# Attention scores and shifts on two halves of TensorE's rows, from two fp32r parts, with the value product inside each step

## The chip, the cores and the metric

The kernel runs on one core of a Trainium2 chip. The metric is the time of one execution in microseconds (us); less is better. A core has TensorE (PE), VectorE (DVE), ScalarE (ACT), GpSimd (POOL), and SyncE (SP), which here only issues DMAs. Each runs its own instruction stream in order, and they wait for each other on semaphores.

## What is computed

```python
x = x + xattn(layernorm(x), ctx, ctx)      # x, ctx: (32, 128, 512)
x = x + ffn(layernorm(x), w_router, w_fc, w_proj)

def xattn(q, k, v):                        # 8 heads, per batch (d = 16) x (m = 512)
    qk = einsum("bdm,bdn->bmn", qh, kh) / sqrt(16)
    return einsum("bmn,bcn->bcm", softmax(qk), vh)

def ffn(x, ...):                           # 2 experts, hidden 2048; one expert per token
    a = square(leaky(einsum("nd,ehd->enh", x, w_fc)))     # h, or 0.5 h if negative
    return einsum("enh,edh->end", a, w_proj) at the chosen expert * its weight
```

## The kernel before

It has two stages. The first, of which all changed parts are, makes the attention of all 32 batches and sorts the resulting rows by expert into `sorted_rows`, with an indirect DMA of POOL. Beside that it splits the expert weights into two fp32r parts, one block of `w_fc` and one of `w_proj` per iteration. The second stage runs the experts over the 33 sorted tiles, once for each half of the hidden dimension.

**The stacks.** Precision beyond bf16 comes from splitting. Keys (the context) and queries (layernormed x) are split in three bf16 parts each by ACT and POOL (`kparts`, `qparts`, `krest`, `qrest`). Six products of parts are needed, so six DMAs each copy a part below the other in `kst` and `qst`: 6 x 16 = 96 partitions (`KR`), one column block per head. A matmul of 96 rows then gives a head's score. `RING` = 3 batches have their stacks at a time.

**Scores and shifts.** The softmax needs the maximum of each row. A *score* (L756) is 128 queries x 512 keys of one head; DVE takes its maximum (L975). When all 32 maxima of a batch are there, PE transposes them (L827), DVE splits the negated values into `cparts` (L1048, L1050), POOL rounds the second (L562), and two DMAs put them into `qst` as rows 96 and 97, where `kst` holds ones (L353). A *shift* (L770) is the product transposed, keys x queries, over 98 rows, so with the maximum already subtracted. ACT takes the exp of it (L611) into `probs`. The *product* (L784) multiplies `probs` by the values and a column of ones, in four heads side by side in columns of the array, and adds up over four steps in `o_bank`.

**The pipeline.** Each engine's stream is `iterations(eng, step)` over `it` from -3 to 32. Iteration `it` has 8 steps `s`. In step `s` PE issues four pairs of a shift (for batch `it`, from the next quad on) and a score (for batches `it + 1` and `it + 2`), then transposes for ACT (`more_for_scalar`: weight blocks at s = 1 and 3, context at s = 5, two counts at s = 6), then the product of quad `s`, then transposes for DVE (`more_for_vector`: output halves at s = 0 and 6, `o_norm` at s = 2, maxima at s = 4). Scores and DVE's transposes go through four PSUM banks in the order `V_ORDER`, shifts and ACT's through three in `A_ORDER`; a bank is written again once `v_read` or `a_read` says that it was read. The product waits for the exps of the step before. ACT between its exps moves `o_bank` out (L686), copies and rounds weights (L670, L679), splits keys and queries and normalises x (L654). DVE normalises the output (L964, L966), adds the residual (L1035, needs `x_res`, and that the scatter of the one buffer `row` is done), and takes two sets of statistics and the experts' difference (L1014). SP's queue in an iteration: the key stack, `x_res`, the query stack, a weight block stored and loaded, the two shift rows, the other weight block, context and x of batch `it + 4`.

## Time and profile before

| | |
|---|---|
| median of 3 runs | 1829.12 us (1823.63 to 1830.5) |
| the profiled execution | 1821.12 us, span 1819.3 us |
| mean granted clock of TensorE, share of full speed | 0.981 |
| busy: PE, DVE, ACT, POOL | 1696.4, 1122.4, 1026.9, 445.8 us |
| DMA | 212.81 MB, 179556 packets |

The span runs from the first to the last instruction. PE counts matmuls, PEld weight loads, which overlap them. A busy time is the union of instructions; single ones can overlap, so the distance from start to start is shorter than the mean duration.

### The profile page before, as it was taken

The numbers are of one execution on the slowest core, as the hardware profiler recorded it, in microseconds if no ns is written. First come the engines' busy times: TensorE is split into PE (matmuls) and PEld (weight loads), VectorE is DVE, ScalarE is ACT, GpSimd is POOL, SyncE is SP. The second block draws the span as 40 slices with busy tenths as digits, with TensorE's granted clock in tenths as the row PEclk, the third lists the DMA queues.
The fourth block names the chain that finished last, engine by engine and source line by source line (L and its number), as shares of the span: only waits on it lengthen the run. The fifth ranks groups of instructions, "written<-read, shape, count | busy, mean of one in ns | idle before, by whom it ended". The sixth has DMA issues, their size and how long they took to land.

```text
span 1819.3 us, 39097 instructions
## 1 busy us (share of the span) xinstructions
PE 1696.4 (93%) x8920; PEld 995.9 (55%) x8921; DVE 1122.4 (62%) x2308; ACT 1026.9 (56%) x1970; POOL 445.8 (25%) x846
## 2 busy tenths in 40 slices
PE   3999999999999999999967999999998999999997
PEld 1333333333333333333316888888887888888885
DVE  7898888888888888888712434334343334344332
ACT  2788887888888888888752333333333333333332
POOL 3344444444444444444230000000000000000000
PEclk8899999999999999999988999999999999999999
DMA  7667768677677786776657211111116412112121
GB/s 126 116 150 150 164 146 153 147 148 152 137 158 152 144 165 143 145 169 147 176 182 278 79 35 46 36 45 46 35 46 236 163 53 69 56 59 69 52 69 35
DMA packets 179556, 212.81 MB, mean 117 GB/s; under 512 B 17408, under 2 KB 132096, under 8 KB 177984
## 3 DMA queue, kind: packets, MB, share of 16 engines
q1 hardware_dynamic: 174240, 195.23, 46.2%
q0 software_dynamic: 5280, 17.11, 2.8%
q8 instruction: 21, 0.34, 0.1%
q14 instruction: 15, 0.12, 0.0%
HBM read 102.11 MB, written 59.57 MB: 89 GB/s over the span
## 4 chain that ended last, share of the span: by engine, by line
PE 57%; DMA 13%; issue 10%; SPq 8%; ACT 5%; POOL 5%; DVE 2%; POOLq 0%; ACTq 0%; DVEq 0%
PE v_bank L877 21%; PE o_bank L926 20%; DMA sorted_rows<-row,slot 6%; DMA qst<-qparts 5%; PE a_bank L745 4%; PE o_bank L784 3%; PE v_bank L756 3%; PE a_bank L770 3%; SPq L331 3%; ACT probs L611 2%; SPq L344 2%; PE v_bank L745 2%; POOL w_lo L504 1%; POOL qrest L569 1%; DMA x_res<-in_x 1%
## 5 line engine op out<-in xcount | busy, mean ns | idle before, releaser
L611 ACT ACTIVATE probs<-a_bank 128x512 f32<-128x512 f32 x1024 | 531.0, 604 | 107.5 <-PE a_bank L770 107.2
L756 PE MATMUL v_bank<-kst,qst 96*128 (+1 forms) x1024 | 396.8, 391 | 66.7 <-DMA qst<-qparts 37.4
L926 PE MATMUL o_bank<-down_sb,act_t 128*128 x1584 | 412.1, 402 | 2.1 <-issue 2.1
L877 PE MATMUL v_bank<-up_sb,f_lnt 128*128 x1584 | 401.8, 402 | 4.0 <-issue 2.1
L770 PE MATMUL a_bank<-qst,kst 98*128 (+1 forms) x1024 | 389.6, 384 | 5.4 <-ACT probs L611 5.2
L877 PEld LDWEIGHTS v_bank<-up_sb,f_lnt 128*128 128x128 f32 x1584 | 294.1, 190 | 75.1 <-issue 9.2
L975 DVE TENSOR_REDUCE max_head<-v_bank 128x1 f32<-128x512 f32 x512 | 318.4, 679 | 25.7 <-PE v_bank L756 25.5
L975 DVE TENSOR_REDUCE maxes<-v_bank 128x1 f32<-128x512 f32 x512 | 326.7, 679 | 2.6 <-PE v_bank L756 2.4
L926 PEld LDWEIGHTS o_bank<-down_sb,act_t 128*128 128x128 f32 x1584 | 287.8, 188 | 63.2 <-issue 3.0
L784 PE MATMUL o_bank<-probs,vt 128*32 128x512 f32 x2048 | 275.1, 609 | 0.0
L1098 DVE TENSOR_TENSOR leaky<-v_bank,half_h 128x512 f32<-128x512 f32 x132 | 91.4, 692 | 253.8 <-ACT half_h L719 253.8
L594 POOL DMA_INDIRECT out<-y_out,y_token x33 | 32.5, 984 | 824.8 <-DVE y_token L1131 824.8
L770 PEld LDWEIGHTS a_bank<-qst,kst 98*128 (+1 forms) x1024 | 99.8, 98 | 245.1 <-issue 145.5
L719 ACT ACTIVATE half_h<-v_bank 128x512 f32<-128x512 f32 x132 | 79.0, 598 | 252.4 <-PE v_bank L877 252.4
L756 PEld LDWEIGHTS v_bank<-kst,qst 96*128 (+1 forms) x1024 | 100.4, 99 | 189.9 <-issue 82.9
L712 ACT ACTIVATE act_t<-a_bank 128x512 fp32r<-128x512 f32 x132 | 78.9, 598 | 184.5 <-PE o_bank L926 111.7
L1104 DVE TENSOR_TENSOR act_t<-a_bank,act_t 128x512 fp32r<-128x512 f32 x132 | 90.0, 682 | 73.7 <-ACT act_t L712 73.7
L726 ACT ACTIVATE act<-leaky 128x512 f32<-128x512 f32 x132 | 83.5, 633 | 76.6 <-DVE leaky L1098 76.6
L745 PE MATMUL a_bank<-ident,act 128*128 128x128 f32 x528 | 79.2, 272 | 7.5 <-ACT act L726 7.5
L504 POOL TENSOR_TENSOR w_lo<-w_raw,w_hi 128x512 fp32r<-128x512 f32 x64 | 83.0, 1298 | 1.7 <-ACT w_hi L679 1.7
L745 PEld LDWEIGHTS a_bank<-ident,act 128*128 128x128 f32 x528 | 65.6, 141 | 27.1 <-ACT act L726 9.4
L542 POOL TENSOR_TENSOR krest<-c_in,kparts 128x512 f32<-128x512 f32 x32 | 36.8, 1151 | 162.2 <-ACT kparts L643 162.2
(100 smaller groups left out, 1334.0 us busy)
## 6 DMA issues: line engine op xcount, KB each, us to landing
kst<-kparts SPq DMA_DIRECT2D x192, 128.0 KB
qst<-qparts SPq DMA_DIRECT2D x192, 128.0 KB, 6.9
rows_in<-sorted_rows SPq DMA_DIRECT2D x66, 258.0 KB, 2.8
down_sb<-down_t SPq DMA_DIRECT2D x8, 2048.0 KB, 12.6
partial<-y_out SPq DMA_DIRECT2D x33, 256.0 KB, 2.9
part_in<-partial SPq DMA_DIRECT2D x33, 256.0 KB, 3.4
c_in<-in_ctx SPq DMA_DIRECT2D x32, 256.0 KB, 5.2
x_in<-in_x SPq DMA_DIRECT2D x32, 256.0 KB, 6.0
```

What stands on the lines that cost most here:

```text
L504: pool.tensor_tensor(w_lo[w][:, :, :], w_raw[w][:, :, :], w_hi[w][:, :, :].bitcast(F32), ALU.subtract).then_inc(w_split[w], 1)
L611: nc.scalar.activation(probs[:, q % 4, hh, :], a_slot(it, s, hh)[0][:, :], ACT.Exp, scale=SCALE).then_inc(a_read, 1)
L726: nc.scalar.activation(act[:, hs % 2, :], leaky[:, hs % 2, :], ACT.Square).then_inc(act_done, 1)
L745: last = nc.tensor.transpose(dst[:, k * P:(k + 1) * P], src[:, k * P:(k + 1) * P], ident[:, :])
L756: nc.tensor.matmul(bank[:, :], qst[0:KR, b % RING, h, j * P:(j + 1) * P], kst[0:KR, b % RING, h, :], start=True, stop=True).then_inc(v_fil ...
L770: nc.tensor.matmul(bank[:, :], kst[0:KR + 2, b % RING, h, c * P:(c + 1) * P], qst[0:KR + 2, b % RING, h, :], start=True, stop=True).then_i ...
L784: last = nc.tensor.matmul(o_bank[32 * hh:32 * hh + 32, :], vt[:, g * GH + hh, c, :], probs[:, q % 4, hh, :], start=(c == 0), stop=(c == NC ...
L877: last = nc.tensor.matmul(h_bank[hs % 2][:, :], f_lnt[:, a, k, :], up_sb[:, expert, w, k, hs * 512:(hs + 1) * 512], start=(k == 0 and (a, ...
L926: last = nc.tensor.matmul(y_bank[:, :], act_t[:, a, k, :], down_sb[:, place, w, k, :], start=(k == 0 and (a, w) == PRODUCTS[0]), stop=(k = ...
L975: nc.vector.reduce_max(dst[:, h * NCH + j:h * NCH + j + 1], v_slot(it, s, j)[0][:, :], AX.X).then_inc(v_read, 1)
L1098: nc.vector.tensor_tensor(leaky[:, hs % 2, :], h_bank[hs % 2][:, :], half_h[:, hs % 2, :], ALU.max).then_inc(leaky_done, 1)
L1104: nc.vector.tensor_tensor(act_t[:, LO, 4 * hs:4 * hs + 4, :], at_bank[hs % 2][:, :].rearrange("p (k n) -> p k n", k=4), act_t[:, HI, 4 * h ...
```

## The change

- Keys and queries are split in two fp32r parts in place of three bf16 ones: one rounding by ACT, one subtraction by POOL each. Three products of parts (high x high, low x high, high x low) take the place of six.
- A head needs 16 x 4 = 64 rows: three for the parts and the fourth for the shift, zeros otherwise. Even heads lie on partitions 0 to 63, odd ones on 64 to 127. The stack is filled by three DMAs of rows 2 KB long, and for queries one more that puts zeros in the four partitions for shift rows. A score or shift is a matmul on 64 rows. In pair j the shift uses the lower half for even j, and the score the other.
- `kst` is filled with ones once at the start by DVE, `qst` with zeros by POOL. Each shift row DMA writes two partitions; POOL's cast of the second goes.
- The product of step `s` is issued ahead of the third pair of step `s`, not after the fourth.
- `row` and `maxes` get `RING` buffers; `max_head` and its copy go. Queries are stacked right behind keys, x is loaded earlier in SP's order, context behind the shift rows, the input statistics are taken at step 0, and ACT's x and queries at steps 1 and 3, the second weight rounding at step 5.
- The two parts of a weight block lie in one tile and are stored by one DMA. The loop holds three iterations in its body.

Core of the diff (of POOL's, ACT's and DVE's step only the new lines; what is left out renames semaphores or adapts indices):

```diff
-    SPLIT = 6
-    KR = SPLIT * DH
+    SPLIT = 3
+    HALF = P // 2
+    RPE = 4
+    PLACES = P // RPE
...
-    K_PART = [0, 1, 0, 1, 2, 0]
-    Q_PART = [0, 0, 1, 1, 0, 2]
+    K_PART = [0, 1, 0]
+    Q_PART = [0, 0, 1]
...
-        kst = sb("kst", [P, RING, H, M], BF16)
-        qst = sb("qst", [P, RING, H, M], BF16)
+        kst = sb("kst", [P, RING, GH, M], F32R)
+        qst = sb("qst", [P, RING, GH, M], F32R)
...
+        kparts = sb("kparts", [P, 2, M], F32R)
+        qparts = sb("qparts", [P, 2, M], F32R)
...
+        vt = sb("vt", [P, NG, 2 * NCH, 2, 2 * DH], F32)
+        vt_next = sb("vt_next", [P, RING, M], F32)
+        maxes = sb("maxes", [P, RING, H * NCH], F32)
+        cparts = sb("cparts", [H * NCH, 2, P], F32R)
...
-        row = sb("row", [P, ROW], F32)
+        row = sb("row", [P, RING, ROW], F32)
...
-        def score_head(it, s):
-
-            return (it + 1, s + LEAD) if s < H - LEAD else (it + 2, s + LEAD - H)
+            first = RING + 2
+            end = first + (NB - 4 - first) // RING * RING
+            for it in range(-3, first):
+                emit(it, it % RING)
+            with eng.Fori(first, end, RING) as n:
+                for k in range(RING):
+                    emit(n + k, (first + k) % RING)
+            for it in range(end, NB + 1):
+                emit(it, it % RING)
+
+        def score_unit(it, s, j):
+
+            u = 2 * s + j // 2
+            return (it + 1, u + H) if u < H else (it + 2, u - H)
+
+        def score_slot(r, s):
+
+            return (r + 1) % RING if s < LEAD else (r + 2) % RING
...
-                wait(sp, krest_done, b)
-                wait(sp, k1_done, b)
+                load_x(b)
+                load_ctx(b)
+
+            def load_x(b):
+
+                wait(sp, stats1_done, b)
+                wait(sp, q_done, b)
+                settled(sp)
+                sp.dma_start(x_in[:, :], x_eh[b]).then_inc(x_loaded, 16)
+
+            def load_ctx(b):
+
+                wait(sp, k_lo_done, b)
+                settled(sp)
                 if not isinstance(b, int) or b > 0:
                     sp.wait_ge(a_read, a_through(b - 4, 5, MORE))
-                sp.dma_start(c_in[:, :], ctx_dh[b]).then_inc(c_loaded, 16)
-                wait(sp, q_done, b)
-                sp.dma_start(x_in[:, :], x_dh[b]).then_inc(x_loaded, 16)
+                    settled(sp)
+                sp.dma_start(c_in[:, :], ctx_eh[b]).then_inc(c_loaded, 16)
...
-            def step(it):
+            def step(it, r):
                 if has(it + 2):
-                    b = it + 2
+                    b, slot = it + 2, (r + 2) % RING
 
                     if not isinstance(b, int) or b >= RING:
                         sp.wait_ge(a_filled, a_through(it - 1, 6, GH - 1))
                         settled(sp)
-                    wait(sp, k3_done, b + 1)
+                    wait(sp, k_hi_done, b + 1)
+                    wait(sp, k_lo_done, b + 1)
+                    if isinstance(b, int) and b < RING:
+                        sp.wait_ge(v_const, 3)
+                        sp.wait_ge(pad_a, 1)
                     for n, part in enumerate(K_PART):
-                        if part == 0:
-                            wait(sp, k1_done, b + 1)
-                        if part == 1:
-                            wait(sp, k2_done, b + 1)
-                        sp.dma_start(kst[n * DH:(n + 1) * DH, b % RING, :, :],
-                                     kparts[:, part, :]).then_inc(k_stacked, 16)
+                        sp.dma_start(kst[n:P:RPE, slot, :, :].bitcast(F32),
+                                     kparts[:, part, :].bitcast(F32)).then_inc(k_stacked, 16)
+                    wait(sp, q_hi_done, b + 1)
+                    wait(sp, q_lo_done, b + 1)
+                    settled(sp)
+                    for n, part in enumerate(Q_PART):
+                        sp.dma_start(qst[n:P:RPE, slot, :, :].bitcast(F32),
+                                     qparts[:, part, :].bitcast(F32)).then_inc(q_stacked, 16)
+                    sp.dma_start(qst[SPLIT:P:PLACES, slot, :, :].rearrange("p h (k n) -> p (h k) n", n=P).bitcast(F32),
+                                 pad_row[0:RPE, 0:P].unsqueeze(1).to_broadcast([RPE, H * NCH // 2, P])).then_inc(q_stacked, 16)
...
-                if has(it + 2):
-                    wait(sp, q1_done, b + 1)
-                    wait(sp, q2_done, b + 1)
-                    wait(sp, q3_done, b + 1)
-                    settled(sp)
-                    for n, part in enumerate(Q_PART):
-                        sp.dma_start(qst[n * DH:(n + 1) * DH, b % RING, :, :],
-                                     qparts[:, part, :]).then_inc(q_stacked, 16)
+                if has(it + 4):
+                    load_x(it + 4)
                 if has(it):
                     store_weights(it, 0)
                 if has(it + 1):
 
-                    b = it + 1
-                    for n, made in ((0, c1_done), (1, c2_done)):
-                        sp.wait_ge(made, b + 1)
-                        sp.dma_start(qst[KR + n:KR + n + 1, b % RING, :, :],
-                                     cparts[:, n, :]).then_inc(c_stacked, 16)
+                    b, slot = it + 1, (r + 1) % RING
+                    for n in (HI, LO):
+                        if n == HI:
+                            sp.wait_ge(c_hi_done, b + 1)
+                        else:
+                            sp.wait_ge(v_read, v_through(it, 4, MORE))
+                        sp.dma_start(qst[SPLIT + n * PLACES:P:HALF, slot, :, :].bitcast(F32),
+                                     cparts[:, n, :].bitcast(F32)).then_inc(c_stacked, 16)
+                if has(it + 4):
+                    load_ctx(it + 4)
                 if has(it):
                     store_weights(it, 1)
...
+                sp.dma_start(dst, w_parts[w][:, :, :, :].rearrange("p a k n -> p (a k) n").bitcast(F32)).then_inc(w_stored[w], 16)
...
+            pool.memset(qst[:, :, :, :].bitcast(F32), 0.0).then_inc(v_const, 1)
...
                     split_weights(it, 0)
                 if has(b):
+
+                    pool.wait_ge(k_hi_done, b + 1)
+                    pool.tensor_tensor(kparts[:, LO, :], c_in[:, :], kparts[:, HI, :].bitcast(F32),
+                                       ALU.subtract).then_inc(k_lo_done, 1)
+                if has(it - 1):
+                    power(row[:, last, M + 1:M + 2], row[:, last, M + 1:M + 2], ve2, mv2_done, ve2_done, rstd2_done, it - 1)
+                if has(b):
+                    pool.wait_ge(q_hi_done, b + 1)
+                    pool.tensor_tensor(qparts[:, LO, :], qf[:, :], qparts[:, HI, :].bitcast(F32),
+                                       ALU.subtract).then_inc(q_lo_done, 1)
                 if has(it + 1):
+                    values(it, it + 1, 0, (r + 1) % RING)
...
+                    if s == 1 and has(b):
+
+                        sc.wait_ge(bias1_done, b + 1)
+                        sc.wait_ge(x_loaded, 16 * (b + 1))
+                        wait(sc, q_lo_done, b)
+                        nc.scalar.activation(qf[:, :], x_in[:, :], ACT.Identity, bias=bias1[:, 0:1],
+                                             scale=rstd1[:, 0:1]).then_inc(q_done, 1)
+                    if (s == 2 or s == 5) and has(it):
+                        round_weights(it, {2: 1, 5: 3}[s])
                     if s == 2 and has(b):
 
                         sc.wait_ge(c_loaded, 16 * (b + 1))
                         wait(sc, k_stacked, 16 * SPLIT * b)
+                        nc.scalar.activation(kparts[:, HI, :], c_in[:, :], ACT.Copy).then_inc(k_hi_done, 1)
+                    if s == 3 and has(b):
                         sc.wait_ge(q_done, b + 1)
+                        wait(sc, q_stacked, 16 * (SPLIT + 1) * b)
+                        nc.scalar.activation(qparts[:, HI, :], qf[:, :], ACT.Copy).then_inc(q_hi_done, 1)
...
-            def score(it, s, j):
-
-                b, h = score_head(it, s)
-                if h == 0 and j == 0:
+            def score(it, r, s, j):
+
+                b, u = score_unit(it, s, j)
+                slot, hp, c = score_slot(r, s), u // NCH, u % NCH
+                top = (1 - j % 2) * HALF
+                if u == 0 and j % 2 == 0:
                     pe.wait_ge(k_stacked, 16 * SPLIT * (b + 1))
-                    pe.wait_ge(q_stacked, 16 * SPLIT * (b + 1))
+                    pe.wait_ge(q_stacked, 16 * (SPLIT + 1) * (b + 1))
                 bank, before = v_slot(it, s, j)
                 wait(pe, v_read, before)
-                nc.tensor.matmul(bank[:, :], qst[0:KR, b % RING, h, j * P:(j + 1) * P],
-                                 kst[0:KR, b % RING, h, :], start=True, stop=True).then_inc(v_filled, 1)
-
-            def shift(it, s, hh):
+                nc.tensor.matmul(bank[:, :], qst[top:top + HALF, slot, hp, c * P:(c + 1) * P],
+                                 kst[top:top + HALF, slot, hp, :], start=True, stop=True).then_inc(v_filled, 1)
+
+            def shift(it, r, s, j):
 
                 b, q = quad(it, s)
-                h, c = (q // NCH) * GH + hh, q % NCH
-                if q == 0 and hh == 0:
+                slot = r if s < NQ - 1 else (r + 1) % RING
+                g, c = q // NCH, q % NCH
+                top, hp = j % 2 * HALF, 2 * g + j // 2
+                if q == 0 and j == 0:
                     pe.wait_ge(c_stacked, 32 * (b + 1))
-                    if isinstance(b, int) and b == 0:
-
-                        pe.wait_ge(v_const, 2)
-                bank, before = a_slot(it, s, hh)
+                bank, before = a_slot(it, s, j)
                 wait(pe, a_read, before)
-                nc.tensor.matmul(bank[:, :], kst[0:KR + 2, b % RING, h, c * P:(c + 1) * P],
-                                 qst[0:KR + 2, b % RING, h, :], start=True, stop=True).then_inc(a_filled, 1)
+                nc.tensor.matmul(bank[:, :], kst[top:top + HALF, slot, hp, c * P:(c + 1) * P],
+                                 qst[top:top + HALF, slot, hp, :], start=True, stop=True).then_inc(a_filled, 1)
...
-            def step(it):
+            def step(it, r):
                 for s in range(NQ):
                     for j in range(NCH):
+                        if j == 2 and has(it):
+                            product(it, s)
                         if a_exists(it, s, j):
-                            shift(it, s, j)
+                            shift(it, r, s, j)
                         if v_exists(it, s, j):
-                            score(it, s, j)
+                            score(it, r, s, j)
                     more_for_scalar(it, s)
-                    if has(it):
-                        product(it, s)
-                    more_for_vector(it, s)
+                    more_for_vector(it, r, s)
...
+            nc.vector.memset(kst[:, :, :, :].bitcast(F32), 1.0).then_inc(v_const, 1)
...
+            def maximum(it, r, s, j):
+                _, u = score_unit(it, s, j)
+                n = (1 - j % 2) * GH * NCH + u
                 dve.wait_ge(v_filled, v_through(it, s, j))
-                nc.vector.reduce_max(dst[:, h * NCH + j:h * NCH + j + 1], v_slot(it, s, j)[0][:, :],
+                nc.vector.reduce_max(maxes[:, score_slot(r, s), n:n + 1], v_slot(it, s, j)[0][:, :],
                                      AX.X).then_inc(v_read, 1)
...
+            def residual(it, b, r):
+
+                dve.wait_ge(v_filled, v_through(it, 2, MORE))
+                dve.wait_ge(res_loaded, 16 * (b + 1))
+                if not isinstance(b, int) or b >= RING:
+                    dve.wait_ge(scattered, 16 * (b - RING + 1))
+                nc.vector.tensor_tensor(row[:, r, 0:M], v_slot(it, 2, MORE)[0][:, :], x_res[:, :],
+                                        ALU.add).then_inc(v_read, 1)
...
+            def step(it, r):
+                b, last, lr = it + 3, it - 1, (r + 2) % RING
                 for s in range(NQ):
                     for j in range(NCH):
+                        if (s, j) == (0, 1):
                             input_stats(b)
+                        if (s, j) == (0, 2):
+                            input_moments(b)
+                        if has(last):
+                            if (s, j) == (3, 1):
+                                row_stats(it, last, lr)
+                            if (s, j) == (3, 2):
+                                row_moments(last, lr)
+                            if (s, j) == (3, 3):
+                                difference(last, lr)
+                            if (s, j) == (4, 1):
+                                choose(last, lr)
                         if v_exists(it, s, j):
+                            maximum(it, r, s, j)
+                    if s == 0 and has(last):
+                        norm(it, s, last, 1)
+                    if s == 2 and has(last):
+                        residual(it, last, lr)
                     if s == 4 and has(it + 1):
                         shifts(it, it + 1)
```

## Rows read from the trace of the kernel before

**Rows 1.** The page, busy time, share and instructions of PE
```profile
PE 1696.4 (93%) x8920; PEld 995.9 (55%) x8921; DVE 1122.4 (62%) x2308; ACT 1026.9 (56%) x1970; POOL 445.8 (25%) x846
```
**Rows 2.** Table of stretches: busy time of each engine, clock, DMA share
```profile
core 0: us, PE busy (x) PEld busy (x) DVE busy (x) ACT busy (x) POOL busy (x), PEclk, DMA share, GB/s
94.25:847.99 753.74, 712.15 (x4191) 270.47 (x4189) 652.82 (x1270) 622.26 (x1219) 347.53 (x679) 1.00 0.74 151
...
1000.00:1800.00 800.00, 793.05 (x3784) 641.84 (x3784) 318.80 (x754) 276.17 (x506) 30.51 (x31) 1.00 0.21 70
```
**Rows 3.** Timeline, DVE: start, duration, line; the residual addition
```profile
94.25 0.69 DVE L1035 TENSOR_TENSOR row<-v_bank,x_res 128x512 f32<-128x512 f32 x1 [0.73 <-DMA x_res<-in_x]
...
847.99 0.69 DVE L1035 TENSOR_TENSOR row<-v_bank,x_res 128x512 f32<-128x512 f32 x1 [2.90 <-DMA sorted_rows<-row,slot]
...
945.74 0.69 DVE L1035 TENSOR_TENSOR row<-v_bank,x_res 128x512 f32<-128x512 f32 x1 [4.14 <-DMA sorted_rows<-row,slot]
```
**Rows 4.** Timeline, PE
```profile
501.33 0.38 PE L770 MATMUL a_bank<-qst,kst 98*128 x1
501.55 0.38 PE L756 MATMUL v_bank<-kst,qst 96*128 x1
501.86 1.06 PE L784 MATMUL o_bank<-probs,vt 128*32 128x512 f32 x8
502.86 0.39 PE L770 MATMUL a_bank<-qst,kst 98*128 x1
...
505.87 0.65 PE L745 MATMUL v_bank<-ident,o_sb 128*128 128x128 f32 x4
506.36 0.38 PE L770 MATMUL a_bank<-qst,kst 98*128 x1
...
526.59 0.38 PE L770 MATMUL a_bank<-qst,kst 98*128 x1
```
**Rows 5.** Waits, 94.25 to 847.99 us: total, times, longest
```profile
DVE row L1035 <- DMA sorted_rows<-row,slot: 49.0, 26, 3.0
...
DVE rsum L964 <- PE v_bank L745: 27.1, 54, 0.6
...
PE v_bank L756 <- DMA qst<-qparts: 17.6, 19, 1.3
...
PE v_bank L756 <- DVE row L1035: 17.2, 21, 1.3
```
**Rows 6.** Timeline, PE, second stage; then two groups of the page
```profile
1204.52 2.73 PE L877 MATMUL v_bank<-up_sb,f_lnt 128*128 x11
...
L877 PEld LDWEIGHTS v_bank<-up_sb,f_lnt 128*128 128x128 f32 x1584 | 294.1, 190 | 75.1 <-issue 9.2
...
L784 PE MATMUL o_bank<-probs,vt 128*32 128x512 f32 x2048 | 275.1, 609 | 0.0
```
**Rows 7.** Timeline, DVE, six reductions
```profile
509.07 3.69 DVE L975 TENSOR_REDUCE maxes<-v_bank 128x1 f32<-128x512 f32 x6
```
**Rows 8.** Timeline, ACT, four exps
```profile
506.85 2.06 ACT L611 ACTIVATE probs<-a_bank 128x512 f32<-128x512 f32 x4 [1.22 <-PE a_bank L770]
```
**Rows 9.** Groups of ACT and DVE, 94.25 to 847.99 us: busy, mean ns
```profile
L648 ACT ACTIVATE kparts<-krest 128x512 bf16<-128x512 f32 x27 | 17.3, 641 | 0.0
...
L991 DVE TENSOR_REDUCE maxes<-max_head 128x16 f32<-128x16 f32 x27 | 4.6, 170 | 0.9
```
**Rows 10.** Timeline of SP's queue; DMA issues, KB each, us to landing
```profile
521.09 1.52 SPq L353 DMA_DIRECT2D qst<-cparts  x2
...
qst<-cparts SPq DMA_DIRECT2D x54, 8.0 KB, 2.0
```
**Rows 11.** Timeline of the start
```profile
0.97 0.48 DVE L948 MEMSET vt<- 128x512 f32 x1 [0.97 <-PEq L1168]
...
25.83 4.20 PE L756 MATMUL v_bank<-kst,qst 96*128 96x512 bf16 x8 [17.67 <-DMA qst<-qparts]
```
**Rows 12.** Table of stretches at the start; timeline, PE
```profile
34.00:36.00 2.00, 1.58 (x5) 0.29 (x3) 2.00 (x4) 0.63 (x1) 1.26 (x2) 1.00 1.11 215
36.00:38.00 2.00, 1.00 (x3) 0.21 (x2) 1.97 (x5) 0.00 (x0) 0.00 (x0) 0.54 1.13 137
...
488.39 1.90 PE L784 MATMUL o_bank<-probs,vt 128*32 128x512 f32 x8
```

234 lines of the change are left out of this document (75 added, 159 removed).

## The prediction

> **What bounds the kernel now.** I read the page's head first, to see which engine is full: TensorE (PE) is busy 93% of a span of 1819.3 us [rows 1]. Then the table of stretches: in the second stage (1000 to 1800 us) PE works 793 of 800 us; the change leaves that stage's instructions alone, so all that it can do happens before 950 us [rows 2]. The timeline of the residual addition (L1035, once per iteration) gives the beat of the attention stage: from 94.25 to 847.99 us stand 28 additions, 27 periods, 753.74 / 27 = 27.92 us for a full iteration [rows 3]. Over exactly that stretch the table has PE at 712, VectorE (DVE) at 653, ScalarE (ACT) at 622 and GpSimd (POOL) at 348 us, so 26.4, 24.18, 23.0 and 12.9 us per iteration [rows 2].
>
> PE's timeline shows a step. Scores and shifts follow each other at 0.22 us (501.33, 501.55). The product starts 0.31 us after the last score, the next shift 1.00 us after the product: 1.09 us with what changing over costs. Four transposes take 0.49 us (505.87 to 506.36) [rows 4]. Per iteration: 64 x 0.219 = 14.0, 8 x 1.09 = 8.7, six groups of transposes 3.0, small ones 0.2, together 25.9 us. The other 2.0 us are stalls, and the waits name them: scores wait 17.6 us in 27 iterations for the DMA that stacks the queries, and 17.2 us for the addition L1035, which itself waits 49.0 us for the scatter of the rows before, since `row` has one buffer. DVE also loses 27.1 us to transposes that stand behind the product [rows 5]. So PE sets the beat, with two DMA waits on top, and DVE is 24.18 / 27.92 = 87% full.
>
> **What the change takes off PE.** The 32 scores and 32 shifts become fp32r matmuls on 64 rows, the shift of a pair on one half of the rows and its score on the other. No row of before shows two row halves at work together. Bounds for a pair: one after the other, at the second stage's fp32r pitch of (2.73 - 0.40) / 10 = 0.23 us (11 in 2.73 us), so 0.46 us; side by side, 0.23 us [rows 6]. The nearest row on working side by side is the product: its 8 instructions of 609 ns each end within 1.06 us, four heads in different columns of the array [rows 4, 6]. That is why I take a value near the lower bound, 0.24 us. PE then needs 32 x 0.24 = 7.7, plus 8.7, plus 3.2: 19.6 us. Changes between pairs and transposes may cost what the one ahead of a product costs, 0.31 - 0.22 = 0.09 us; 14 of them are 1.3, so 20.9 us.
>
> The row shows a weight load of 190 ns at each fp32r matmul on all rows, hidden at a pitch of 0.23 us [rows 6]. The Trainium skill (TensorE: Matmul & The Clock Gate, "Part 3: Packing small matmuls") says that a weight load overlaps running matmuls only when its row group differs; here the score of one pair and the shift of the next use the same half. By the row the iteration comes to the sum below, by the rule to rival C; the trace so far speaks against the rule.
>
> **What bounds it afterwards: DVE.** Its 32 reductions stay, at (3.69 - 0.68) / 5 = 0.60 us [rows 7], and nearly all its other work; only the copy of `max_head` goes, 0.17 us [rows 9]. So the floor of an iteration is 24.18 - 0.17 = 24.0 us. Its waits fall away: `row` gets three buffers (49.0 / 27 = 1.8 us); the queries' DMAs go out right behind the keys', over four steps ahead of the first score (17.6 / 27 = 0.65 us on PE); transposes for the norms no longer stand behind the product (27.1 / 27 = 1.0 us). What is late next is nothing but the reductions themselves.
>
> ACT loses two splits of 0.64 us [rows 9]: 23.0 - 1.3 = 21.7 us. POOL loses two of its four subtractions and a cast and was only 12.9 us busy; never the bound.
>
> **What the moved product costs.** It waits for the last exp of the step before, and behind it in PE's queue stand the third and fourth shift and score, for which ACT and DVE wait. From the point where ACT could start another exp: 0.12 us until the exp is out (it lasts 0.60 us, and (2.06 - 0.60) / 3 = 0.49 us is the pitch) [rows 8], 1.09 product, 0.49 from the start of a shift to its exp (506.36 on PE, 506.85 on ACT) [rows 4, 8], two exps 0.97: 2.7 us is the shortest step. ACT's other work stands ahead of a step's first two exps and hides in it in part. Step by step DVE asks 3.7, 2.4, 3.0, 3.8, 3.0, 2.4, 3.0, 2.4 us (2.4 for four reductions, 0.6 to 0.7 for each 512-wide operation besides, 0.5 for the shifts' parts), sum 23.7. ACT with PE asks 2.7, 2.7, 3.1, 3.0, 3.5, 2.7, 2.9, 2.7, sum 23.3. If the buffers (four banks for DVE, three for ACT) evened everything out, 24.0 us would stand; if they evened out nothing, the larger of each step: 3.7 + 2.7 + 3.1 + 3.8 + 3.5 + 2.7 + 3.0 + 2.7 = 25.2. I take 24.7 us, just above the middle. The product itself is covered by the two banks that ACT and DVE each still have to empty; without that cover it would cost up to 1.1 us a step.
>
> **DMAs.** On SP's queue six key DMAs become three, six query DMAs three and one of zeros: 7 instead of 12 of about 0.7 us, the same bytes in rows twice as long. Four weight stores become two. `load_x` moves ahead in SP and `load_ctx` behind the shift rows; each still has over a step of slack. The shift rows are tighter. Now their two issues take 521.09 to 522.61 us, they land 2.0 us after an issue, near 523.9, and the shift at 526.59 needs them: 2.7 us of slack [rows 4, 10]. Steps 5 and 6 become shorter (about 5.5 us in place of 6.6), POOL's cast goes; about 1 to 1.5 us of slack is left. No row shows a DMA into two partitions; I cost it at the same 2.0 us, and a longer one is rival B.
>
> **The sum.** 27 x (27.92 - 24.7) = 87 us. From 848 to 946 us lie four more iterations in 97.8 us [rows 3], the first two still full: I take -7. Ahead of the first score, at 25.8 us, fewer hops and DMAs lead to the stack, but `kst` and `qst` are filled first: 0.48 us for 512 elements on DVE makes 5.8 us for 6144 [rows 11]. Between +6 from that and -10, half of what now lies between the first stack's issues and the first score, I take -3 for the whole start. Together -97: 1821.1 becomes 1724 us in terms of the profiled execution. That one lay 8.0 us below the median of 1829.1, so 1732 us. A measurement of this kernel can tell about 0.5%, 9 us, from no change.
>
> **Rivals.**
> B. *The shift rows come late.* For it: two partitions as target, 1 us of slack. Against: they are 16 KB in all. Landing 2.5 us later stalls PE by 1.5 us per iteration: 1732 + 40 = 1772 us.
> C. *The halves don't work side by side.* If only the weight load on the same half is exposed, a pair costs 0.23 + 0.19 = 0.42 us [rows 6], PE needs 13.4 + 8.7 + 3.2 + 0.7 = 26.0 us, and the kernel 1829 - 27 x 1.9 - 7 = 1771 us. One after the other, at 0.46, it is 26.6 to 27: 1829 - 35 - 6 = 1788 us. Against it stands the product's concurrency, for it that no row shows one in rows of the array.
> D. *Slower: TensorE's clock falls.* PE's work drops from 25.9 of 27.9 us to 20.9 of 24.7. From 34 to 36 us PE was busy 1.58 of 2 us at a granted clock of 1.00, from 36 to 38 us 1.00 of 2, and the clock fell to 0.54, towards the lower level (1.2 GHz). At the lower level a product takes 1.90 us in place of 1.06 [rows 12, 4], a pair 0.46: a step 4 x 0.46 + 1.9 + 0.8 = 4.5, an iteration 36 us. The gain is gone once (27.9 - 24.7) / (36 - 24.7) = 28% of the time runs so; at half the time an iteration takes 30.4 us, 1829 + 66 - 10 = 1885 us. Against it: each step has one gap of at most 0.8 us, while in that start PE waited at every matmul.
> E. *The new order of SP or POOL stalls each iteration by 2 to 3 us*, so that little moves: 1795 to 1829 us. For it: in SP several waits stand ahead of the shift rows. Against: each names work at least a step old.
>
> **Chances.** Forecast 0.58, B 0.10, C 0.15, E 0.11, D 0.06. The forecast's own range is 1705 (the floor of 24.0 us) to 1755 (25.2 us and 0.3 us more for changes of shape, nothing at the start). The range for 8 in 10 takes in B and C: 1700 to 1790. Faster by over 0.5%: 0.58 + 0.10 + 0.15 and 0.08 of E = 0.91; within 0.5%: 0.03; slower: 0.06.
>
> **What would show it.** Right: residual additions 24 to 25.3 us apart; DVE busy over 93% between them; no wait of the addition for `sorted_rows`, none of PE for the query stack; shift and score of a pair starting together and pairs under 0.3 us apart; PE busy well under 26 us per iteration. Wrong: pairs 0.4 us apart (C); PE waiting for `qst<-cparts` ahead of step 7 (B); a granted clock under 0.9 over the stretch (D); additions 27 us apart with DVE waiting for PE (E). The second stage must stay as long as before.

## The result and the profile after

The changed kernel takes 1809.89 us (median of 7 runs, 1808.71 to 1812.29), the kernel before 1823.63 us (7 runs). The ratio is 0.9931, with a 95% interval of 0.9908 to 0.9955: 0.7% faster where 5% was forecast. The profiled execution took 1810.63 us, 87 us more than the 1724 us that the sum gave for it.

The page's head and clock line, then the table of stretches; the stretch from the first of the 28 residual additions to the last, the second stage, one ordinary period and one long one, then the first idle time of that long one and what follows:

```profile
PE 1645.1 (91%) x8920; PEld 1011.4 (56%) x8921; DVE 1110.8 (61%) x2276; ACT 990.8 (55%) x1906; POOL 406.9 (22%) x751
...
PEclk9999999898989999999978999999999999999999
```
```profile
core 0: us, PE busy (x) PEld busy (x) DVE busy (x) ACT busy (x) POOL busy (x), PEclk, DMA share, GB/s
89.40:833.07 743.67, 664.43 (x4187) 277.41 (x4185) 647.98 (x1243) 589.77 (x1162) 309.92 (x594) 0.96 0.49 155
1000.00:1800.00 800.00, 790.49 (x3768) 639.36 (x3766) 316.43 (x750) 273.46 (x499) 31.47 (x32) 1.00 0.21 67
474.86:500.52 25.66, 23.95 (x159) 10.17 (x155) 23.98 (x48) 21.82 (x44) 11.28 (x22) 1.00 0.52 166
500.52:534.85 34.33, 27.31 (x157) 11.51 (x155) 24.22 (x48) 21.81 (x44) 11.53 (x22) 0.85 0.40 126
...
518.00:521.00 3.00, 1.03 (x8) 0.30 (x4) 0.04 (x1) 1.22 (x3) 0.17 (x1) 1.00 1.05 399
521.00:531.00 10.00, 6.67 (x23) 2.87 (x24) 5.83 (x12) 1.93 (x4) 1.07 (x3) 0.50 0.28 87
```

The first of these rows answers to [rows 2]. Work went away as it should: PE has 664 us in place of 712, DVE 648 in place of 653. But the stretch only shrank from 753.74 to 743.67 us. The additions L999 (L1035 before) tell why [rows 3]. Twenty-one of the 27 periods last 25.45 to 25.72 us; six last 33.57 to 34.93 us. One of the six lies in each pass from the end of the body of DVE's loop back to its start, and in no other place. The changed kernel's loop over `it` has three iterations in its body, from `it` = 5 on, so it is passed seven times and jumps back six times. The excess is 6 x (34.34 - 25.65) = 52 us.

DVE's timeline around one jump back, 514 to 535 us (start, duration, line and tile, and in brackets the idle time ahead and what ended it):

```profile
514.40 2.50 DVE L978 TENSOR_REDUCE maxes<-v_bank 128x1 f32<-128x512 f32 x4
520.96 0.69 DVE L978 TENSOR_REDUCE maxes<-v_bank 128x1 f32<-128x512 f32 x1 [4.06 <-issue]
521.57 0.68 DVE L984 BATCH_NORM_STATS2 stats<-x_in 128x6 f32<-128x512 f32 x1
522.17 0.67 DVE L978 TENSOR_REDUCE maxes<-v_bank 128x1 f32<-128x512 f32 x1
525.89 0.18 DVE L991 BATCH_NORM_AGGREGATE mv<-stats 128x2 f32<-128x6 f32 x1 [3.05 <-issue]
...
534.85 0.68 DVE L999 TENSOR_TENSOR row<-v_bank,x_res 128x512 f32<-128x512 f32 x1
```

Twice DVE stands still, 4.06 and 3.05 us, and "issue" says that it waits for nothing that the profile shows. PE, ACT and SP run into full or empty buffers behind it. PE's timeline of the same place:

```profile
521.71 1.12 PE L746 MATMUL v_bank<-ident,o_sb 128*128 128x128 f32 x4 [2.68 <-DVE maxes L978]
522.75 0.79 PE L772 MATMUL a_bank<-qst,kst 64*128 64x512 f32 x1
...
526.74 0.79 PE L759 MATMUL v_bank<-kst,qst 64*128 64x512 f32 x1 [2.62 <-DVE maxes L978]
527.46 1.93 PE L786 MATMUL o_bank<-probs,vt 128*32 128x512 f32 x8
```

After the first idle time a shift lasts 0.79 us and after the second a product 1.93 us instead of 1.06. The granted clock is 1.00 from 518 to 521 us and 0.50, the lower level (1.2 GHz), from 521 to 531 us: it falls once, in the first idle time, and is still low in the second. Over the whole period it is 0.85. In all, 7.1 us of idle time on DVE make the period 8.7 us longer.

The waits from 94 to 850 us (total, times, longest), which answer to [rows 5]:

```profile
ACT probs L620 <- PE a_bank L772: 151.6, 197, 5.9
...
DVE maxes L978 <- PE v_bank L759: 50.0, 95, 1.1
...
PE o_bank L786 <- ACT o_sb L687: 43.0, 56, 1.1
...
DVE maxes L978 <- issue: 23.6, 6, 4.1
...
DVE mv L991 <- issue: 17.4, 6, 3.1
```

The waits for the scatter and for the query stack are gone. New is that the product waits for ACT's copy of `o_bank`, 43.0 us in 56 times, twice per iteration.

At the end of the stage, DVE's timeline of the last additions and then SP's: the last two additions wait 6.76 and 6.58 us for `x_res`, and the load for the one at 914.56 goes out at 902.34 only, right behind a load of expert weights. The 4.59 us at 863.21 are called "issue", but they are the same wait. Their load goes out at 854.04, behind two loads of expert weights issued from 846.45 on, and takes 9.1 us to land (the view of issues from 854 to 855 us, last line below), so until 863.1; the median of `x_res` is 3.8 us. In e1 it is there too (4.62 us), so it doesn't come from the loop. That the weight loads are what delays it was not tested.

```profile
863.21 0.69 DVE L999 TENSOR_TENSOR row<-v_bank,x_res 128x512 f32<-128x512 f32 x1 [4.59 <-issue]
889.16 0.69 DVE L999 TENSOR_TENSOR row<-v_bank,x_res 128x512 f32<-128x512 f32 x1
914.56 0.69 DVE L999 TENSOR_TENSOR row<-v_bank,x_res 128x512 f32<-128x512 f32 x1 [6.76 <-DMA x_res<-in_x]
935.42 0.69 DVE L999 TENSOR_TENSOR row<-v_bank,x_res 128x512 f32<-128x512 f32 x1 [6.58 <-DMA x_res<-in_x]
```
```profile
901.17 1.13 SPq L387 DMA_DIRECT2D up_sb<-up_t  x1
902.34 0.45 SPq L360 DMA_DIRECT2D x_res<-in_x  x1
```
```profile
x_res<-in_x SPq DMA_DIRECT2D x1, 256.0 KB, 9.1
```

### The profile page after: what moved, and what is told of

Read it like the earlier page. It is cut to its first block, busy times and chain, and to the rows that moved or that the text cites. A ratio compares the mean times of both kernels' runs of the same rounds, so it can differ in the third digit from the quotient of the medians.

```text
span 1808.9 us, 35067 instructions
## 1 busy us (share of the span) xinstructions
PE 1645.1 (91%) x8920; PEld 1011.4 (56%) x8921; DVE 1110.8 (61%) x2276; ACT 990.8 (55%) x1906; POOL 406.9 (22%) x751
## 4 chain that ended last, share of the span: by engine, by line
PE 83%; ACT 6%; issue 6%; DVE 3%; DMA 1%; POOL 0%; SPq 0%; ACTq 0%; DVEq 0%; POOLq 0%
PE v_bank L879 21%; PE o_bank L928 20%; PE o_bank L786 13%; PE a_bank L772 13%; PE a_bank L746 6%; PE v_bank L759 4%; PE v_bank L746 3%; DVE maxes L978 2%; ACT probs L620 2%; ACT o_sb L687 2%; PE v_bank L823 1%; ACT qparts L663 1%; DMA x_res<-in_x 1%; PE v_bank L828 0%; DVE stats L984 0%
## 5 line engine op out<-in xcount | busy, mean ns | idle before, releaser
L978 DVE TENSOR_REDUCE maxes<-v_bank 128x1 f32<-128x512 f32 x1024 | 648.9, 680 | 92.5 <-PE v_bank L759 65.9
L620 ACT ACTIVATE probs<-a_bank 128x512 f32<-128x512 f32 x1024 | 550.6, 607 | 177.4 <-PE a_bank L772 174.4
L759 PE MATMUL v_bank<-kst,qst 64*128 64x512 f32 x1024 | 419.1, 486 | 37.9 <-DVE maxes L978 19.4
L772 PE MATMUL a_bank<-qst,kst 64*128 64x512 f32 x1024 | 404.5, 467 | 9.6 <-ACT probs L620 9.4
L772 PEld LDWEIGHTS a_bank<-qst,kst 64*128 64x128 f32 x1024 | 171.9, 188 | 313.6 <-ACT probs L620 228.7
L786 PE MATMUL o_bank<-probs,vt 128*32 128x512 f32 x2048 | 280.1, 619 | 47.6 <-ACT o_sb L687 46.9
L759 PEld LDWEIGHTS v_bank<-kst,qst 64*128 64x128 f32 x1024 | 174.5, 193 | 55.0 <-DVE maxes L978 34.9
L524 POOL TENSOR_TENSOR w_parts<-w_raw,w_parts 128x512 fp32r<-128x512 f32 x64 | 82.1, 1282 | 368.1 <-ACT w_parts L680 368.1
L786 PEld LDWEIGHTS o_bank<-probs,vt 128*32 128x32 f32 x2048 | 42.5, 109 | 122.2 <-issue 56.7
L1142 DVE SCALAR_TENSOR_TENSOR y_out<-o_bank,top_w,part_in 128x512 f32<-128x512 f32 x33 | 24.8, 751 | 73.8 <-PE o_bank L928 73.8
```

The lines of the kernel that those rows point to most:

```text
L524: pool.tensor_tensor(w_parts[w][:, LO, :, :], w_raw[w][:, :, :], w_parts[w][:, HI, :, :].bitcast(F32), ALU.subtract).then_inc(w_split[w], 1)
L620: nc.scalar.activation(probs[:, q % 4, j, :], a_slot(it, s, j)[0][:, :], ACT.Exp, scale=SCALE).then_inc(a_read, 1)
L759: nc.tensor.matmul(bank[:, :], qst[top:top + HALF, slot, hp, c * P:(c + 1) * P], kst[top:top + HALF, slot, hp, :], start=True, stop=True). ...
L772: nc.tensor.matmul(bank[:, :], kst[top:top + HALF, slot, hp, c * P:(c + 1) * P], qst[top:top + HALF, slot, hp, :], start=True, stop=True). ...
L786: last = nc.tensor.matmul(o_bank[32 * hh:32 * hh + 32, :], vt[:, g, 2 * c + hh % 2, hh // 2, :], probs[:, q % 4, hh, :], start=(c == 0), s ...
L978: nc.vector.reduce_max(maxes[:, score_slot(r, s), n:n + 1], v_slot(it, s, j)[0][:, :], AX.X).then_inc(v_read, 1)
```

## The experiments

Eighteen kernels ran. "Written out" means that an engine's stream has no loop: the iterations stand one behind the other in its program. A period is the time between two residual additions inside the stage. Ratios are against the kernel before, with 95% intervals; where only one time stands, it is one run, beside runs of the kernel before with medians of 1816 to 1820 us.

### First theory: the jump back on DVE

Theory 1: the gaps come from DVE's program going back to the start of its loop. Rival 2: the DMA queues and the stacks' burst. Rival 3: a wait on another engine that the profile puts down wrongly.

**e1**, the changed kernel with DVE's stream alone written out:

```
         def iterations(eng, emit, written_out=False):
+            if written_out:
+                for it in range(-3, NB + 1):
+                    emit(it, it % RING)
+                return
...
-            iterations(dve, step)
+            iterations(dve, step, written_out=True)
```


> The changed kernel, with only DVE's loop written out: no jump back on DVE; the other four engines keep the loop with three iterations in its body. Theory 1 (DVE waits for its own instructions after each jump back, because a body of three iterations is longer than what it holds ready): the six long periods (34.3 us against 25.65) vanish, 1810 - 6 x 8.7 = 1758 us, all periods 25.5 to 25.7 us. Rival 2 (the long periods come from DMAs: the stacks' burst holds up x for the statistics): the DMAs are the same, so six periods stay at about 34 us and the time at 1810. Rival 3 (any engine's jump back does it): PE or ACT then shows the gap, periods of 28 to 34 us stay, 1780 to 1810.

Measured 1759.39 us, 0.9686 (0.9635 to 0.9737). All periods are 25.45 to 25.67 us, and nothing else of the kernel changed. Theory 1 holds for all 50 us, rivals 2 and 3 fall.

**e2**, the same for all five engines.

> The changed kernel with the loop written out on all engines. Theory 1: the other engines' jumps cost nothing, so as with only DVE written out, about 1758 us. Rival 3: clearly faster than with DVE alone, by up to 6 x 5 = 30 us.

Measured 1754.2 us, 0.9641 (0.9599 to 0.9684), periods 25.45 to 25.51. The loops of the other engines cost at most the 5 us between e1 and e2. Its four runs (1753.6 to 1754.6) all lie below those of e1 (1758.5 to 1767.6), and the difference isn't at the jumps: in e1 the periods inside the loops are 25.65 us and those ahead of them and behind them 25.46, as all are in e2.

**e3**, the kernel before with three iterations in the body of DVE's loop (one was there): is the longer body enough?

```
-            iterations(dve, step)
+            iterations(dve, step, body=RING)
```


> The kernel before, with three iterations in the body of DVE's loop only; every other engine as before. Theory 1: seven passes, six jumps back, each with 7 to 9 us of gap on DVE: 1824 + 45 to 55 = 1870 to 1880 us. Rival 2 (DMAs of the change): no difference, 1824.

Measured 1820.42 us, 0.9997 (0.9965 to 1.003). DVE has no wait of the kind "issue" inside the stage: the length alone isn't the cause. The compiled programs gave the next idea. In the changed kernel 308 instructions of DVE stand ahead of the loop and 268 in its body; in e3, 320 and 272.

**e6** and **e7**, the changed kernel with 16 and 32 instructions ahead of the loop that do nothing but raise a semaphore (323 and 339 ahead):

```
+            for _ in range(16):
+                settled(dve)
             iterations(dve, step)
```


> The changed kernel with 16 more semaphore instructions on DVE ahead of its loop (323 instead of 307 or so), nothing else. The loop of 268 instructions then starts elsewhere. Theory 1b (it is the place of the body in DVE's stream, not its length alone, that decides whether its head must be fetched again; a body of 272 instructions behind 320 had no gap): the six long periods vanish or shrink, about 1760 us. Theory 1a (length alone, together with the DMAs of this kernel): 1810 us, six periods of 34 us.

> As the run with 16, with 32 instructions. Theory 1b: about 1760 us, like the run with 16, or 1810 if the good places are narrow. Theory 1a: 1810 us.

Measured 1760.17 and 1762.34 us, no long period in either. Sixteen instructions that do no work take 50 us off: the place of the body in the program counts.

**e8**, e3 with 52 such instructions (371 ahead), and **e12**, the changed kernel with 64 (371 ahead).

> The kernel before with three iterations in DVE's loop body and 52 semaphore instructions ahead of it, 372 ahead of the body in place of 320. Theory 1b: a bad place for a body of 272 may lie here, and six gaps of 3 to 9 us appear, 1840 to 1875 us. Theory 1a: no gap, 1820 us.

> The changed kernel with 64 more semaphore instructions on DVE ahead of its loop. Theory 1b with places that repeat every 64 instructions: the six long periods are back, 1815 us. Without such a repeat: like 16 and 32, 1765 us. Length alone: 1815 us.

Measured 1820.81 and 1766.07 us, no gap in either. So it doesn't repeat every 64.

**e13**, **e14**, **e15**: 8, 128 and 256 such instructions in the changed kernel (315, 435 and 563 ahead). **e16**: 16 of them as the last ones of the loop's body and none ahead, so that only its end moves.

> The changed kernel with eight instructions that only raise a semaphore ahead of VectorE's loop (16, 32 and 64 of them took all six long periods away). If any shift of the loop's place does, the periods are 25.65 us throughout and the time is near 1760. If the place must pass a border that lies further than eight instructions off, the six periods of about 34.3 us are still there and the time is near 1810.

> 128 such instructions ahead of the loop. If the gap comes back at places that repeat every 128 instructions, six long periods and a time near 1812; if it does not repeat so, periods of 25.65 us and 1765 to 1772.

> 256 such instructions ahead of the loop. If the gap comes back at places that repeat every 256 instructions, six long periods and a time near 1816; if what counts is only that the loop begins late enough in the program, periods of 25.65 us and 1768 to 1780.

> The sixteen instructions stand at the end of the loop's body and not ahead of it: the body begins where it does in the changed kernel and ends sixteen instructions later. If the place of the body's first instruction decides, the six long periods of about 34.3 us stay (time near 1812). If the place of its end and of the jump back decides, they are gone (time near 1762).

Measured 1760.5 us without a gap (e13); 1820.9, 1834.85 and 1814.05 us with all six long periods (e14, e15, e16). Of the first two, 12 and 24 us go to the empty instructions themselves: the first addition comes that much later than in the changed kernel. The gap is back after 128 and after 256 instructions, and the place of the body's first one decides, not where the jump stands.

**e17**, e3 with 116 of them, so that its body stands at 435 as in e14. **e18**, the changed kernel with 100 (407 ahead).

> The kernel before with three iterations in the body of VectorE's loop (272 instructions) and 116 semaphore instructions ahead of it, so that 435 instructions stand ahead, as in the changed kernel with 128 ahead of the loop, which had the gap (435 ahead, a body of 268). If place and length of the body are the whole condition, there are six long periods of about 36.6 us (27.9 and 8.7) and the time is near 1880. If the changed work around the jump takes part in it (what the other engines and the queues do then), there is no gap and the time is near 1824.

> The changed kernel with 100 semaphore instructions ahead of VectorE's loop: 407 ahead, which is 23 beyond a multiple of 128. The gap was there with 308, 435 and 563 ahead (52, 51 and 51 beyond such a multiple) and not with 315, 323, 339 and 371 (59, 67, 83 and 115). If every place up to a border between 52 and 59 has the gap, six long periods and a time near 1816; if only a narrow stretch has it, periods of 25.65 us and about 1766.

e18: 1767.95 us, no gap, so the stretch of bad places is narrow. e17: 1893.73 us, 73 us above e3, with six periods of 36.6 to 39.2 us; 10 of the 73 us go to the 116 instructions (the first addition is at 104.31 in place of 94.58). DVE's timeline of e17 at one of its six jumps back:

```profile
482.05 0.17 DVE L1003 TENSOR_REDUCE maxes<-max_head 128x16 f32<-128x16 f32 x1 [5.38 <-issue]
482.16 1.29 DVE L987 TENSOR_REDUCE maxes<-v_bank 128x1 f32<-128x512 f32 x2
490.46 1.29 DVE L987 TENSOR_REDUCE maxes<-v_bank 128x1 f32<-128x512 f32 x2 [7.01 <-issue]
```

That answers the miss of e3: with the same place and length the kernel before has the gap too, so the changed work is not needed for it.

The profile also shows what is fetched. The list of DMA queues has two of kind "instruction" (packets, MB, share). First the changed kernel's, then one of e6, whose q8 is the same:

```profile
q8 instruction: 30, 0.49, 0.1%
q14 instruction: 54, 0.44, 0.1%
```
```profile
q14 instruction: 24, 0.20, 0.0%
```

A packet of q14 is 0.44 MB / 54 = 8 KB. It isn't DVE's alone, since e2 has 46 of them and e1 30. The queue's row for 518.6 to 521 us and that for 523.5 to 526 us have one packet each: one in each idle time of DVE. They stand in 519 to 519.5 and in 523.5 to 524 us, and DVE goes on at 520.96 and 525.89 only, so the packet's own time isn't the whole gap. In the two kernels the same body stands 15 places apart, and the changed kernel fetches 30 packets more, five per jump. The others agree: e14, e15 and e16 have 55, 56 and 54 packets, e13 and e18 24 and 25; e17 has 49 and e3 18. With 128 instructions more ahead of the loop it is one packet more, so an instruction takes 64 bytes (an estimate from 8 KB / 128). A body of 268 is two blocks of 128 and 12 instructions: it touches three blocks of a fixed grid at most places and four at about 12 of 128. Beyond a multiple of 128 the gap was there at 51 and 52, and it was not at 23, 59, 64 (e3), 67, 83 and 115. That fits three blocks being kept and a fourth one not. But the edges of the stretch weren't looked for, so this grid is argued and not shown.

The Trainium skill (Runtime: NRT & Kernel Launch, "Instruction fetch mechanics") says that a taken branch to a place outside the buffered blocks has to wait for a fetch, and gives a block as 16 KiB or 256 instructions. The runs agree with the first, with 3.9 and 2.9 us per jump (23.6 and 17.4 us in six). For DVE they don't agree with the second: its gap repeats every 128 instructions and the packets of q14 are of 8 KB. Those of q8 are of 16 KB (0.49 MB / 30).

### What the change itself gives

**e4**, the changed kernel with the product behind the fourth pair, where it stood before (the loops as in the change).

```
-                        if j == 2 and has(it):
-                            product(it, s)
...
                     more_for_scalar(it, s)
+                    if has(it):
+                        product(it, s)
```


> The changed kernel with the product back behind the fourth pair of its step. Theory (the moved product waits in steps 0 and 4 for ACT to empty its bank, 43 us in 27 iterations by the waits, and PE's shifts queue behind it): regular periods fall from 25.65 to 24.4 to 25.0 us, 1810 - 27 x 0.9 = 1785 us or a little more, since the norms wait behind the product again. Rival (the move is what lets the exps flow, by its place between pairs): periods of 26 us and more, 1820 us. The six long periods stay.

Measured 1820.97 us, 1.0008 (0.9983 to 1.0032), ordinary periods 26.0 us inside the loops, the six long ones 35.05 to 35.98. The theory missed, the rival was right: the moved product is 11 us faster and isn't a cost. It gains 0.37 us in an ordinary period inside the loops and 1.3 us in a long one, but nothing in the periods outside them, which are 25.45 us in both kernels; what it is worth with every loop written out wasn't tried. In e4 the product never waits for ACT's copy, and DVE waits for the transposes behind the product again (`rsum`, 0.5 us at most each). PE's timeline of e4:

```profile
540.81 0.50 PE L772 MATMUL a_bank<-qst,kst 64*128 64x512 f32 x1
540.82 0.73 PE L759 MATMUL v_bank<-kst,qst 64*128 64x512 f32 x2
541.15 0.39 PE L772 MATMUL a_bank<-qst,kst 64*128 64x512 f32 x1
541.38 0.39 PE L759 MATMUL v_bank<-kst,qst 64*128 64x512 f32 x1
541.38 0.39 PE L772 MATMUL a_bank<-qst,kst 64*128 64x512 f32 x1
```

Shift and score start within 0.01 us of each other. The first pair behind other work holds PE for 0.34 us (540.81 to 541.15) and the next one 0.23 (541.15 to 541.38).

**e10**, e1 with the score of a pair on the same half of the rows as its shift:

```
-                top = (1 - j % 2) * HALF
+                top = j % 2 * HALF
...
-                n = (1 - j % 2) * GH * NCH + u
+                n = j % 2 * GH * NCH + u
```


> DVE's loop written out, and the score of a pair on the same half of the rows as its shift, so that the two can't run at once. The result is the same, the heads come in another order. Theory (the halves do work side by side, at 0.34 us a pair in place of 0.24): pairs at 0.46 us, PE 32 x 0.12 = 3.8 us more per iteration, periods 26.5 to 27.5 us, 1759 + 27 x 1.3 = 1795 us. Rival (nothing ran side by side): pairs stay at 0.34 us, 1759 us.

Measured 1782.15 us, 0.9794 (0.9746 to 0.9842), period 26.40 us against 25.65. PE's timeline of e10:

```profile
499.65 0.49 PE L777 MATMUL a_bank<-qst,kst 64*128 64x512 f32 x1
499.99 0.39 PE L764 MATMUL v_bank<-kst,qst 64*128 64x512 f32 x1
500.03 0.50 PE L777 MATMUL a_bank<-qst,kst 64*128 64x512 f32 x1
500.37 0.39 PE L764 MATMUL v_bank<-kst,qst 64*128 64x512 f32 x1
500.69 1.07 PE L791 MATMUL o_bank<-probs,vt 128*32 128x512 f32 x8
```

Now the score starts 0.34 us after its shift, and two pairs take 1.04 us to the product. In the changed kernel they take 0.67 (500.00 to 500.67):

```profile
500.00 0.49 PE L772 MATMUL a_bank<-qst,kst 64*128 64x512 f32 x1
500.01 0.72 PE L759 MATMUL v_bank<-kst,qst 64*128 64x512 f32 x2
500.34 0.39 PE L772 MATMUL a_bank<-qst,kst 64*128 64x512 f32 x1
500.67 1.06 PE L786 MATMUL o_bank<-probs,vt 128*32 128x512 f32 x8
501.66 0.49 PE L772 MATMUL a_bank<-qst,kst 64*128 64x512 f32 x1
```

In e10 the next shift, on the other half, starts 0.04 us after the score, so some of the work is still side by side; 23 us were lost and not the 36 expected. That the halves work side by side is shown.

**e11**, e1 with one buffer for `row` and the addition waiting for the scatter before it, as before the change:

```
-        row = sb("row", [P, RING, ROW], F32)
+        row = sb("row", [P, 1, ROW], F32)
...
+                wait(dve, scattered, 16 * b)
```


> DVE's loop written out, `row` with one buffer as before. Theory of the prediction (the scatter wait cost 1.8 us of DVE's time per iteration and goes with three buffers): it comes back, 1.5 to 3 us per period, since the beat is shorter and the scatter takes 6 us to land, 1759 + 27 x 2 = 1813 us. Rival (the scatter now lands in time because the DMA queues are emptier): 1759 us.

Measured 1759.63 us, 0.9666 (0.9619 to 0.9714), the same as e1. POOL issues the scatter at 515.13 us and it lands 5.2 us later; the next addition is at 524.88. In the kernel before the scatter went out at 506.88 and the addition at 513.35 waited for it. So three buffers are not what removed the wait. The scatter now goes out 15.9 us after its own addition (499.23) in place of 20.7 (486.16 to 506.88), and lands in 5.1 us in the median in place of 7.5.

**e5**, e1 with the first half of `o_bank` copied at the end of step 3 and not in step 4, and **e9**, all engines written out and each copy between the second and the third exp of steps 3 and 7:

```
+                    if j == 2 and (s == 3 or s == 7) and has(it):
+                        o_evac(it, s // 4)
...
-                    if s == 0 and has(it - 1):
-                        o_evac(it - 1, 1)
-                    if s == 4 and has(it):
-                        o_evac(it, 0)
```


> DVE's loop written out, and ACT's copy of `o_bank` half 0 directly behind the exps of step 3, ahead of the weight copy and the query split, instead of at the head of step 4. Theory (the moved product of step 4 waits for that copy): the waits of the product for it fall from 43 to about 15 us in 27 iterations, regular periods from 25.65 to 24.7 to 25.0 us, 1759 - 27 x 0.8 = 1737 us. Rival (DVE's work sets the period anyway): 25.5 us and 1757.

> All loops written out, and ACT's copies of `o_bank` between the second and third exp of steps 3 and 7, where ACT otherwise waits for the product to pass. Theory (what is left above DVE's floor of 24.0 us comes from the product waiting for the copies and from ACT's work standing ahead of exps): periods fall from 25.2 to 24.4 to 24.9 us, 1738 - 27 x 0.5 = 1725 us. Rival (DVE's own order and latencies set 25.2): 1738 us.

Measured: e5 1743.51 us, 0.9589 (0.9548 to 0.963), period 25.18; e9 1728.42 us, 0.9498 (0.9452 to 0.9545), period 24.59. e9 beats both kernels: 5% below the one before. The product's waits for the copies over 27 periods are 41.4 us in the changed kernel, 13.8 in e5, 44.6 in e2 and none in e9. The table of stretches of e9 over 27 periods, then its DVE waits over the same:

```profile
87.96:751.89 663.93, 646.49 (x4187) 263.05 (x4185) 639.82 (x1243) 587.46 (x1162) 306.94 (x594) 1.00 0.55 174
```
```profile
DVE maxes L985 <- PE v_bank L766: 21.3, 54, 0.5
```

DVE is busy 96% of the stretch, 23.7 us per iteration of 24.59; its only wait is for scores, 0.8 us per iteration.

## Why the prediction was wrong

The miss of 87 us in the profiled execution is made up of +52 for the jumps, 27 x (25.60 - 24.7) = +24 for the periods as they are without them (25.60 is the mean of the 21 ordinary ones), +12 at the end and -2 at the start: 1724 + 86 = 1810 us, against 1810.63. The 52 us alone put the time outside the range: e1, without them, takes 1759 us.

- **The step that failed: the sum had no term for DVE's loop.** The diff put three iterations in the body of every loop. The part on the change went through matmuls, waits, buffers and DMAs, and left out the program itself. 52 us, and none of B to E describes it. It is not a cost of three iterations as such: e3 (272), e6 and e13 (268) have bodies of that length without it. No row of before showed such a gap, so the sum had no price for it, but it belonged among the rivals.
- **The forecast's iteration of 24.7 us was 25.6 without a jump.** I let ACT's other work hide in a step and didn't ask what the moved product itself waits for. It now stands in the middle of step 0 and step 4 and writes `o_bank`, which ACT has yet to copy out: `PE o_bank <- ACT o_sb`, 43.0 us. With the copies moved (e9) that wait is gone and the period is 24.59 us, 0.87 less than in e2. That is the price of the copies' place. How much of it is the wait isn't told apart: e9 also takes them from ahead of the exps of steps 0 and 4. Nor does 24.59 next to 24.7 confirm the sum by steps; in e9 DVE is busy 96%, so it is mostly the floor that shows.
- **The move of the product.** I counted it as a cost, with 2.7 us for the shortest step. By e4 it gains 11 us in all. The price of standing in the middle of a step was right in kind only for the copies.
- **The pair.** Side by side, as forecast, and 0.23 us for a pair behind a pair (e4). The score of one and the shift of the next use the same half there, so a weight load of 0.19 us is hidden on the same half too. Rival C is out by e4 and e10. But the 0.10 us for a change of shape comes at both groups of pairs of a step, since the product cuts it in two: 0.34 + 0.33 for two pairs where I had 0.24 each. Four transposes take 0.58 us in place of 0.49. With these, 16 x 0.67 + 8 x 0.99 + 6 x 0.58 + 0.2 = 22.3 us where I had 20.9. PE's busy time in an ordinary period is 23.95 us; the other 1.6 us are not accounted for. DVE is just as full, so the runs don't show what this cost by itself.
- **DVE as the bound** was right in its size: 23.98 of 25.66 us busy, floor 24.0. It reaches that bound only in e9.
- **The waits.** Those for the scatter, the query stack and the norms' transposes went, as forecast. The reason given for the first was wrong: 1.8 us per iteration were credited to three buffers of `row`, and e11 has one and is as fast.
- **End and start.** From the last full addition to 935.42 us it takes 102.35 us, 4.6 more than before and not 7 less: `x_res` comes late three times, for 4.59, 6.76 and 6.58 us. The start gained 4.85 us (-3 forecast). The second stage stayed at 873.5 us.
- **Rivals.** B: no wait of PE for the shift rows. D: the clock fell only behind DVE's gaps, 0.96 over the stretch. E: its time came out, its mechanism didn't; no queue of SP or POOL stalls the ordinary periods. Of the signs named for the forecast, two missed besides: additions 24 to 25.3 us apart, and every pair under 0.3 us.
- **The range.** Its lower end of 1705 us is 1821.1 - 27 x 3.9 - 10, so it stands in terms of the profiled execution, 8 us below the median in which the rest of the range is told. The result lies beyond the other end.

## What to carry to other kernels

When a change lengthens a loop's body, look at every engine's program too: compare a period that holds the jump back with one that doesn't. Idle time "issue" there, with more packets in an instruction queue, points to a fetch; "issue" by itself doesn't, as the late `x_res` at 863.21 shows. A few empty instructions ahead of the loop, or a written-out stream on the engine that sets the beat, tell at once whether it is that. And when work is moved into the middle of a step, ask of the moved work itself which buffer it writes and who has yet to empty it.

## What the runs showed of the hardware

- A jump back on DVE can cost 4.06 + 3.05 us (5.38 + 7.01 in e17) or nothing, with the same instructions, according to where the body begins within 128 instructions: 8 more of them ahead took 50 us away. Packets of one instruction queue are of 8 KB, of the other 16 KB. How much of a fetch's length is due to the full data queues wasn't tried.
- Two fp32r matmuls on 64 rows each, on different halves, run together: 0.23 us for both, and 0.34 when other work stood ahead.
- A load of `x_res` behind two loads of expert weights landed 9.1 us after its issue, against 3.8 us in the median.
- PE's clock fell to the lower level in an idle time of 2.68 us and stayed there for 10 us, with another idle time of 2.62 us in them: the granted clock of the period is 0.85, and a product took 1.93 us.
